# A three-layer graph network on one core: compares over rows of 342 and 513, lap loads at other units, and a softmax round whose sums, logits and penalties stand at other places

## The chip, the core and the metric

One core of a Trainium2 chip runs the whole program. Its engines work side by side and meet at semaphores: PE (TensorE, matrix products), DVE (VectorE), ACT (ScalarE), POOL (GpSimd) and SP (SyncE, which here only issues DMAs). The metric is device time in microseconds (us) for one execution, from three runs; the trace comes from one more execution under the profiler.

## The reference

A graph has 6250 nodes with 64 features and 200,000 edges sorted by their target `dst`. Three layers pass messages, and a softmax aggregation with a small perceptron follows.

```python
h = relu(layernorm(x))
for l in range(3):
    m   = relu(concat([h[dst], h[src], edge_attr]) @ msg_w[l] + msg_b[l])
    agg = segment_sum(m, dst)
    h   = relu(concat([h, agg]) @ upd_w[l] + upd_b[l])
x = x + h
h = relu(layernorm(x))
msg = relu(h[src]) + 1e-7
e   = exp(msg * t - segment_max(msg * t, dst)[dst])
w   = e / segment_sum(e, dst)[dst]
out = segment_sum(msg * w, dst) + h
x = x + relu(out @ W1 + b1) @ W2 + b2
```

## The kernel before

The edges are cut into units of 1024: two halves of the edge list, 512 edges of each, which lie as 2 x 64 features on the 128 partitions. Seven units are a lap, two laps a turn, 14 turns a round, so a round has 28 laps or 196 units. There are four rounds: one for each layer, and the softmax round.

Of a lap's seven units six are *fetched*: POOL gathers the source rows from `table` with eight indirect DMAs per unit (L531), by indices in `idx`, into one of 12 slots of `G`. The seventh unit is *dense*: its source rows are picked with products on PE. For each of 49 blocks of nodes DVE compares the differences `away` between the edges' sources and a partition's first node with the block's number (`hot`, L1070: int16 in, bf16 out, 1024 results), which gives a one-hot matrix in one of 14 buffers `oh`; PE multiplies it with three bf16 pieces of the table (`pick`, L803, six products). The 49 compares and picks are spread over the units of the lap ahead: seven per unit in the layer rounds, 10, 10, 10, 10, 9, 0, 0 in the softmax round. `away` is made once a lap by `spread` (L1062) from the indices `near`.

In a unit of a layer round PE turns the start rows `V` (L829), makes edge-attribute and gathered parts (L835, L838), turns the sums of the unit ahead (L812) and does seven picks. DVE fills the start rows along the edges with a scan (L1106), adds (`pre`, L1110), does three compares, waits for ACT's ReLU (L626), scans the sums (`sT`, L1117) and does four compares. The scans use `keep`, which tells where a new target begins. ACT copies the turned sums out and stores them.

SP issues the loads of each unit in program order: `At` (attributes) and `V`, two units ahead of PE since each has two buffers. At unit 1 of a lap it first issues the next lap's `keep`, `idx` and `near`, each behind a wait: for DVE's sums scan of the dense unit, for PE's products, and for the last spread. SP passes no wait before it is met, so what stands behind in its program waits too.

In the softmax round a unit j runs on PE as `front` of unit j + 2 (turn the messages, L886), `picks`, `back` of unit j (turn two sums, L903, which waits for DVE's scan of unit j); on ACT as `front` of unit j + 1 (logit into the one bank `psL`, L685, and penalty, L689), `middle` of unit j (exponents), `back` of unit j - 1 (copy and store the sums, L714); on DVE as `front` of unit j + 1 (maximum scan L1202, difference L1206), the compares, and `back` of unit j (L1214, L1216, L1219).

No planner sets the order; it is the order of the code in each engine's block.

## Time and profile before

| | us |
|---|---|
| median of 3 runs | 7810.91 (7801.71 to 7812.89) |
| the profiled execution | 7810.76 |
| its span, first to last instruction | 7808.9 |
| a layer round, from POOL's first gather to the last units (rows 1) | about 1735 |
| the softmax round, likewise (rows 1) | about 1809 |
| PE, DVE, ACT, POOL busy in the span | 6464.4, 5269.1, 1671.9, 5721.9 |

Busy time of POOL is that of its instructions alone; the time in which it issues stands as idle time put down to "issue". Rows by line give a group of equal instructions, its count, the time in which at least one ran, the mean of one in ns, and the idle time of the engine just ahead of them with what ended it. DVE's and PE's instructions overlap a little with the next.

### The profile page before, as it was taken

How to read it: one execution, taken by the hardware profiler on the slowest of the kernel's cores; microseconds unless marked ns; L12 is line 12 of the kernel's file. 1: busy time of each engine (PE TensorE's matmuls, PEld its weight loads, DVE VectorE, ACT ScalarE, POOL GpSimd, SP SyncE). 2: the span in 40 equal slices, each digit the busy share in tenths (PEclk: the TensorE clock that was granted, in tenths of full speed). 3: DMA queues.
4: the chain of work that ended last, by engine and by line, in shares of the span. 5: the costliest groups of instructions: out<-in, count | busy, mean ns of one | idle time of the engine just before them, and what ended most of it. 6: DMA issues, size and time to landing. Idle time of an engine off the chain costs nothing. (4 is left out here: it accounts for less than half of the span.)

```text
span 7808.9 us, 146215 instructions
## 1 busy us (share of the span) xinstructions
PE 6464.4 (83%) x45931; PEld 3676.4 (47%) x45931; DVE 5269.1 (67%) x9173; ACT 1671.9 (21%) x2928; POOL 5721.9 (73%) x5779
## 2 busy tenths in 40 slices
PE   2599999999589999999949999999986777777777
PEld 1355555555245555555525555555543444444444
DVE  6366666666356666666626666666667888888886
ACT  0011111111111111111111111111113454544453
POOL 3777777777677777777777777777766777777774
PEclk9999999999789999999969999999987888888886
DMA  8344444444244444444424444444432444444442
GB/s 340 79 106 115 108 108 109 109 109 109 55 101 110 106 115 107 109 110 109 105 50 107 109 110 107 115 109 109 108 86 85 128 131 127 130 126 131 126 133 86
DMA packets 1180192, 884.88 MB, mean 113 GB/s; under 512 B 802627, under 2 KB 954886, under 8 KB 1179462
## 3 DMA queue, kind: packets, MB, share of 16 engines
q1 hardware_dynamic: 731414, 318.56, 16.4%
q10 hardware_dynamic: 262720, 361.38, 12.8%
q0 software_dynamic: 185456, 195.90, 11.9%
q8 instruction: 502, 8.22, 0.4%
q14 instruction: 100, 0.82, 0.0%
HBM read 500.86 MB, written 374.35 MB: 112 GB/s over the span
## 5 line engine op out<-in xcount | busy, mean ns | idle before, releaser
L531 POOL DMA_INDIRECT G<-table,idx x5376 | 5302.3, 986 | 1700.5 <-issue 1646.9
L803 PE MATMUL psN<-oh,pieces 128*64 128x512 bf16 x32928 | 3796.6, 387 | 21.8 <-issue 21.8
L803 PEld LDWEIGHTS psN<-oh,pieces 128*64 128x64 bf16 x32928 | 1839.7, 112 | 1748.3 <-issue 167.8
L1070 DVE TENSOR_SCALAR oh<-away 128x1024 bf16<-128x1024 int16 x5488 | 2093.3, 439 | 178.2 <-PE psN L803 100.5
L1117 DVE TENSOR_TENSOR_SCAN sT<-keep,sT,psN 128x512 f32<-128x512 uint8 x588 | 750.2, 1276 | 559.3 <-ACT psN L626 552.8
L630 ACT ACTIVATE So<-psS 128x512 f32<-128x512 f32 x588 | 352.2, 599 | 3334.4 <-PE psS L812 3334.4
L1106 DVE TENSOR_TENSOR_SCAN afill<-keep,afill,psV 128x512 f32<-128x512 uint8 x588 | 746.8, 1270 | 470.3 <-PE psV L829 469.8
L829 PE MATMUL psV<-ident,V 128*128 128x128 f32 x2352 | 416.8, 303 | 579.8 <-DMA V<-start_rows 556.7
L838 PEld LDWEIGHTS psB<-ident,G 128*128 128x128 f32 x4032 | 569.8, 218 | 478.5 <-issue 407.9
L838 PE MATMUL psB<-ident,G 128*128 128x128 f32 x4032 | 676.9, 319 | 32.8 <-DMA G<-table,idx 32.4
L1110 DVE TENSOR_TENSOR pre<-afill,psB 128x512 f32<-128x512 f32 x504 | 346.4, 687 | 492.9 <-PE psB L838 487.9
L829 PEld LDWEIGHTS psV<-ident,V 128*128 128x128 f32 x2352 | 266.1, 149 | 858.1 <-issue 509.7
L626 ACT ACTIVATE psN<-pre 128x512 f32<-128x512 f32 x588 | 353.7, 602 | 1463.7 <-DVE pre L1110 935.8
L835 PE MATMUL psB<-At,wc 32*128 32x512 f32 x1008 | 641.0, 719 | 0.0
L903 PE MATMUL psS<-ident,sT 128*128 128x128 f32 x784 | 167.6, 345 | 395.0 <-DVE sT L1219 395.0
L812 PE MATMUL psS<-ident,sT 128*128 128x128 f32 x2364 | 429.6, 310 | 25.9 <-DVE sT L1117 25.6
L812 PEld LDWEIGHTS psS<-ident,sT 128*128 128x128 f32 x2364 | 362.5, 210 | 38.1 <-DVE sT L1117 27.9
L903 PEld LDWEIGHTS psS<-ident,sT 128*128 128x128 f32 x784 | 118.6, 211 | 478.0 <-DVE sT L1219 447.5
L1110 DVE TENSOR_TENSOR pre<-afill,psN 128x512 f32<-128x512 f32 x84 | 57.8, 688 | 397.9 <-PE psN L848 397.9
L1202 DVE TENSOR_TENSOR_SCAN big<-psV,big,pre 128x512 f32<-128x512 f32 x196 | 251.7, 1284 | 93.5 <-ACT pre L689 83.1
L1216 DVE TENSOR_TENSOR_SCAN afill<-psS,afill,big 128x512 f32<-128x512 f32 x196 | 249.9, 1275 | 0.0
L1219 DVE TENSOR_TENSOR_SCAN sT<-psS,sT,big 128x512 f32<-128x512 f32 x196 | 246.1, 1256 | 0.0
(144 smaller groups left out, 3432.7 us busy)
## 6 DMA issues: line engine op xcount, KB each, us to landing
V<-start_rows SPq DMA_DIRECT2D x1176, 128.0 KB
sums<-So ACTq DMA_DIRECT2D x1176, 128.0 KB
numden<-So ACTq DMA_DIRECT2D x392, 256.0 KB
G<-table,idx POOLq DMA_INDIRECT x5376
near<-src_rows SPq DMA_DIRECT2D x112, 512.0 KB
start_rows<-So ACTq DMA_DIRECT2D x32, 1617.0 KB, 12.2
keep<-keep_d SPq DMA_DIRECT2D x226, 224.0 KB
maxima<-big ACTq DMA_DIRECT2D x196, 256.0 KB
```

The costliest lines, as they stand in the source:

```text
L531: pool.indirect_dma_start(out=G[:, g, k, h, :], out_offset=None, in_=table, in_offset=bass.IndirectOffsetOnAxis(ap=idx[:, q, c + 2 * k + h ...
L626: nc.scalar.activation(psK[:, :], pre[:, r, :], ACT.Relu).then_inc(m_ready, 1)
L630: nc.scalar.activation(rows, psS[r][:, :].rearrange("p (k h f) -> p k h f", k=K, h=2), ACT.Copy).then_inc(so_ready, 1)
L803: ins = pe.matmul(psD[D * h:D * h + D, :], pieces[:, a, s, :], oh[:, n, h * UE:(h + 1) * UE], start=(a == 0 and s == 0), stop=False, skip_ ...
L812: ins = pe.transpose(psS[r][:, k * P:(k + 1) * P], by_k(sT[:, r, :], k), ident[:, :])
L829: ins = pe.transpose(by_k(psV[r][:, :], k), V[:, r, k].rearrange("p h f -> p (h f)"), ident[:, :])
L835: pe.matmul(psB[r][:, :], wc[:, :], At[:, r, :], start=True, stop=False)
L838: ins = pe.matmul(by_k(psB[r][:, :], k), G[:, slot(j), k].rearrange("p h f -> p (h f)"), ident[:, :], start=False, stop=(k == K - 1))
L1070: ts(oh[:, oh_at(q, a), :], away[:, q, :], float(a), None, ALU.is_equal).then_inc(oh_ready, 1)
L1106: nc.vector.tensor_tensor_scan(afill[:, r, :], kept, psV[r][:, :], afill[:, 1 - r, UE - 1:UE], ALU.mult, ALU.add).then_inc(filled, 1)
L1110: nc.vector.tensor_tensor(pre[:, r, :], afill[:, r, :], (psD if dense(j) else psB[r])[:, :], ALU.add)\
L1117: nc.vector.tensor_tensor_scan(sT[:, r, :], kept, psK[:, :], sT[:, 1 - r, UE - 1:UE], ALU.mult, ALU.add).then_inc(s_ready, 1)
```

## The change

There are three edits.

1. `near` gets 1026 columns instead of 1024. In the layer rounds `spread` reads and writes 3 rows of 342, and `hot` reads 3 rows of 342 and writes 2 rows of 513, of which PE reads 512 each. In the softmax round both work on 2 rows of 512. The softmax round begins with one more spread, since the layout differs.
2. SP loads `near` at unit 2 of a lap, `keep` at unit 3 and `idx` at the dense unit, for the lap after the next, once the last gather of this lap has landed. The softmax round's loads change likewise.
3. In the softmax round PE turns the sums of unit j - 1 at unit j, and ACT makes logit and penalty of unit j + 2 behind the exponents of unit j.

```diff
+NEAR = 2 * (UE + 1)
+AWAY = NEAR // 3 + 2
...
-        near = sb("near", [P, 2 * UE], I32)
-        away = sb("away", [P, LAPS, 2 * UE], I16)
-        oh = sb("oh", [P, OH_SLOTS, 2 * UE], BF16)
+        near = sb("near", [P, NEAR], I32)
+        away = sb("away", [P, LAPS, 3 * AWAY], I16)
+        oh = sb("oh", [P, OH_SLOTS, 2, NEAR // 2 + 1], BF16)
...
+        def near_rows(late):
+            if late:
+                return near[:, :].rearrange("p (h e) -> p h e", h=2)[:, :, 0:UE]
+            return near[:, :].rearrange("p (r e) -> p r e", r=3)
+
+        def away_rows(q, late):
+            if late:
+                return away[:, q, 0:2 * UE].rearrange("p (h e) -> p h e", h=2)
+            return away[:, q, :].rearrange("p (r e) -> p r e", r=3)[:, :, 0:NEAR // 3]
+
+        def hot_rows(n, late):
+            return oh[:, n, :, 0:UE if late else NEAR // 2]
...
-                        if j % LAP == 1:
-                            sp.wait_ge(s_ready, freed(w, 2))
+                        if j % LAP == 2:
+                            sp.wait_ge(away_ready, (l * TURNS + i) * LAPS + (q + 1))
+                            sp.sem_inc(sp_turn, 1)
+                            load_near(i * LAPS + (q + 1))
+                        if j % LAP == 3:
+                            sp.wait_ge(s_ready, freed(w, 4))
+                            sp.sem_inc(sp_turn, 1)
                             load_keep(i * LAPS + (q + 1), 1 - q)
-                            sp.wait_ge(b_ready, freed(w, 2))
-                            load_idx(i * LAPS + (q + 1), 1 - q)
-                            sp.wait_ge(away_ready, (l * TURNS + i) * LAPS + (q + 1))
-                            load_near(i * LAPS + (q + 1))
+                        if j % LAP == LAP - 1:
+                            sp.wait_ge(gathered[slot(j - 1)], (l * TURNS + i) * 128 + 128)
+                            sp.sem_inc(sp_turn, 1)
+                            load_idx(i * LAPS + (q + 2), q)
...
-                    sp.wait_ge(b_ready, done(v + LAYERS * UNITS))
-                    load_idx(i * LAPS + (q + 1), 1 - q)
-                    sp.wait_ge(away_ready, (i + LAYERS * TURNS) * LAPS + (q + 1))
+                    sp.wait_ge(away_ready, (i + LAYERS * TURNS) * LAPS + (q + 2))
+                    sp.sem_inc(sp_turn, 1)
                     load_near(i * LAPS + (q + 1))
+                    if not last:
+                        sp.wait_ge(gathered[slot(q * LAP + FETCHED - 1)], i * 128 + (LAYERS * TURNS * 128 + 128))
+                        sp.sem_inc(sp_turn, 1)
+                        load_idx(i * LAPS + (q + 2), q)
...
-                    if not (last and j == TURN - 1):
-                        front(*after(i, j))
                     middle(i, j)
+                    if not (last and j >= TURN - 2):
+                        front(*after(*after(i, j)))
                     if not (first and j == 0):
                         back(*ahead(i, j))
...
                     picks(i, j)
-                    back(i, j)
+                    if not (first and j == 0):
+                        back(*ahead(i, j))
...
-                ts(oh[:, oh_at(q, a), :], away[:, q, :], float(a), None, ALU.is_equal).then_inc(oh_ready, 1)
+                ts(hot_rows(oh_at(q, a), late), away_rows(q, late), float(a), None, ALU.is_equal).then_inc(oh_ready, 1)
```

SP, a lap's first units in a layer round. Before, all three loads stand ahead of unit 1's V:

```order
L400 ISA [waits s_ready]
L400 DMA keep<-keep_d 64x3584
...
L396 ISA [waits b_ready]
L396 DMA idx<-src 128x48
...
L404 ISA [waits away_ready]
L404 DMA near<-src_rows 128x1024
L433 ISA [waits b_ready]
L433 DMA At<-attr 32x512
L437 ISA [waits v_turned,seam_stored]
L437 DMA V<-start_rows 128x4x64
```

Now near stands ahead of unit 2's loads, keep ahead of unit 3's, and idx, behind the gathers of slot 5, ahead of the dense unit's:

```order
L421 ISA [waits away_ready]
L421 DMA near<-src_rows 128x1026
...
L417 REGISTER_ALU [waits s_ready]
L417 DMA keep<-keep_d 64x3584
...
L413 ISA [waits gathered5]
L413 DMA idx<-src 128x48
...
L455 ISA [waits b_ready]
L455 DMA At<-attr 32x512
L459 ISA [waits v_turned,seam_stored]
L459 DMA V<-start_rows 128x4x64
```

The wait for the sums scan (`s_ready`) has moved from unit 1 to unit 3, and a wait for gathers is new.

ACT, one unit in the softmax round's loop (psV1 is the logit's bank, psS1 that of an exponent, psS0 and psV0 hold turned sums). Before:

```order
L685 ACTIVATE psV1<-psN1,t_col 128x512 [waits diff_ready]
L689 ACTIVATE pre<-keep 128x512 [waits max_ready]
L697 ISA [waits max_ready]
L697 DMA maxima<-big 128x512
L700 ACTIVATE big<-big 128x512 [waits diff_ready,s_ready]
L701 ACTIVATE big<-big 128x512
L703 ACTIVATE big<-big 128x512 [waits bend_ready]
L705 ACTIVATE psS1<-big 128x512 [waits s_ready]
...
L714 ACTIVATE So<-psS0 128x4x2x64 [waits s_stored1,s_turned]
L714 ACTIVATE So<-psV0 128x4x2x64
```

Now:

```order
L723 ISA [waits max_ready]
L723 DMA maxima<-big 128x512
L726 ACTIVATE big<-big 128x512 [waits diff_ready,s_ready]
L727 ACTIVATE big<-big 128x512
L729 ACTIVATE big<-big 128x512 [waits bend_ready]
L731 ACTIVATE psS1<-big 128x512 [waits s_ready]
...
L711 ACTIVATE psV1<-psB0,t_col 128x512 [waits diff_ready]
L715 ACTIVATE pre<-keep 128x512 [waits max_ready]
L740 ACTIVATE So<-psS0 128x4x2x64 [waits s_stored1,s_turned]
L740 ACTIVATE So<-psV0 128x4x2x64
```

Logit and penalty stand behind the exponents, and they are those of one unit later than before.

PE, the first units of the softmax round (psN1 and psB0 take the messages of units 2 and 3). Before:

```order
L886 MATMUL psN1<-ident,G 128x128 [waits logit_ready,weighted_ready]
...
L903 MATMUL psS0<-ident,sT 128x128 [waits so_ready]
L903 MATMUL psS0<-ident,sT 128x128 x3
L903 MATMUL psV0<-ident,afill 128x128 x4
L883 REGISTER_ALU [waits gathered3]
L886 MATMUL psB0<-ident,G 128x128 [waits logit_ready,weighted_ready]
```

Now:

```order
L913 MATMUL psN1<-ident,G 128x128 [waits logit_ready,weighted_ready,gathered2]
...
L913 MATMUL psB0<-ident,G 128x128 [waits logit_ready,weighted_ready,gathered3]
...
L930 MATMUL psS0<-ident,sT 128x128 [waits so_ready,s_ready]
L930 MATMUL psS0<-ident,sT 128x128 x3
L930 MATMUL psV0<-ident,afill 128x128 x4
```

The first turned sums stand behind the messages of unit 3, where they stood ahead of them, with unit 1's picks (left out) in between.

## Rows read from the trace of the kernel before

**Rows 1.** Two rounds: length, busy (count) of PE, PEld, DVE, ACT, POOL; clock

```profile
2155.00:3890.00 1735.00, 1597.68 (x11392) 891.36 (x11394) 1132.21 (x1961) 231.66 (x386) 1325.91 (x1343) 0.93 0.43 109
...
5905.00:7714.00 1809.00, 1329.28 (x10466) 798.80 (x10467) 1531.66 (x2575) 883.80 (x1567) 1323.28 (x1344) 0.86 0.41 126
```

**Rows 2.** POOL by line, 2300 to 3700: count, busy us, mean ns, idle before

```profile
L531 POOL DMA_INDIRECT G<-table,idx x1085 | 1071.2, 987 | 330.7 <-issue 328.3 <-PE psB L838 1.5 <-PE psN L848 0.9
```

**Rows 3.** Two of POOL's lines, whole span: ns minimum/median/maximum, first and last start

```profile
L531 POOL DMA_INDIRECT G<-table,idx x5376: 939/947/4626, 255.0 to 7674.1; - x200
...
L581 POOL DMA_INDIRECT big<-numden,end_i x49: 941/947/1188, 7728.9 to 7789.9; - x49
```

**Rows 4.** The timeline of one unit in the second layer round: start, length, instruction

```profile
3012.11 1.16 PE L838 MATMUL psB<-ident,G 128*128 128x128 f32 x8
...
3013.10 0.64 PE L812 MATMUL psS<-ident,sT 128*128 128x128 f32 x4
...
3013.49 1.03 POOL L531 DMA_INDIRECT G<-table,idx  x1 [0.30 <-issue]
...
3013.67 4.51 PE L803 MATMUL psN<-oh,pieces 128*64 128x512 bf16 x40
...
3013.98 1.09 DVE L1070 TENSOR_SCALAR oh<-away 128x1024 bf16<-128x1024 int16 x3
...
3014.82 1.07 POOL L531 DMA_INDIRECT G<-table,idx  x1 [0.30 <-issue]
...
3016.20 0.94 POOL L531 DMA_INDIRECT G<-table,idx  x1 [0.31 <-issue]
3016.38 1.28 DVE L1117 TENSOR_TENSOR_SCAN sT<-keep,sT,psN 128x512 f32<-128x512 uint8 x1 [1.30 <-ACT psN L626]
```

**Rows 5.** DVE by line and shape, 2300 to 3700

```profile
L1070 DVE TENSOR_SCALAR oh<-away 128x1024 bf16<-128x1024 int16 x1104 | 424.7, 442 | 19.8
L1117 DVE TENSOR_TENSOR_SCAN sT<-keep,sT,psN 128x512 f32<-128x512 uint8 x158 | 201.6, 1276 | 148.2 <-ACT psN L626 148.2
...
L1110 DVE TENSOR_TENSOR pre<-afill,psB 128x512 f32<-128x512 f32 x135 | 92.8, 687 | 122.7 <-PE psB L838 120.9 <-DVE afill L1106 0.7
L1062 DVE TENSOR_SCALAR away<-near,node_f 128x1024 int16<-128x1024 int32 x22 | 16.3, 740 | 0.0
L1110 DVE TENSOR_TENSOR pre<-afill,psN 128x512 f32<-128x512 f32 x22 | 15.1, 688 | 105.9 <-PE psN L848 105.9
```

**Rows 6.** PE's turning of V by line, 2300 to 3700

```profile
L829 PE MATMUL psV<-ident,V 128*128 128x128 f32 x632 | 112.8, 305 | 97.5 <-DMA V<-start_rows 91.5 <-issue 6.0
```

**Rows 7.** The timeline at a lap's second unit, SP's queue and PE

```profile
3044.24 1.19 SPq L400 DMA_DIRECT2D keep<-keep_d  x2
...
3047.44 1.34 SPq L437 DMA_DIRECT2D V<-start_rows  x2
...
3054.13 1.11 PE L829 MATMUL psV<-ident,V 128*128 128x128 f32 x4 [3.12 <-DMA V<-start_rows]
```

**Rows 8.** DMA issues: count, KB each, us from issue to landing

```profile
out<-res SPq DMA_DIRECT2D x12, 128.0 KB, 1.7
```

**Rows 9.** PE's waits in the first layer round: us in total, times, longest

```profile
PE psB L838 <- DMA G<-table,idx: 11.8, 9, 3.0
```

**Rows 10.** POOL by line in the softmax round, 6100 to 7500

```profile
L531 POOL DMA_INDIRECT G<-table,idx x1063 | 1040.5, 979 | 361.3 <-issue 318.0 <-DMA idx<-src 41.2 <-PE psB L886 1.8
```

**Rows 11.** PE's waits in the softmax round, 6100 to 7600

```profile
PE psS L903 <- DVE sT L1219: 339.2, 142, 6.3
```

**Rows 12.** DVE by line and shape in the softmax round, 6100 to 7500

```profile
L1070 DVE TENSOR_SCALAR oh<-away 128x1024 bf16<-128x1024 int16 x1078 | 405.3, 432 | 77.0 <-PE psN L803 74.0
L1202 DVE TENSOR_TENSOR_SCAN big<-psV,big,pre 128x512 f32<-128x512 f32 x154 | 197.8, 1284 | 58.4 <-ACT pre L689 49.9
```

**Rows 13.** The timeline where a turn of the softmax round ends

```profile
6961.22 0.15 DVE L1198 COPY big<-big 128x1 f32<-128x1 f32 x1 [3.04 <-issue]
```

**Rows 14.** The chain that ended last, its first work: start, length, what

```profile
7713.61 1.12 PE psS L903 x4
```

More of the change, by code:

```diff
@@ L60 @@
 PIECES = 3
+NEAR = 2 * (UE + 1)
+AWAY = NEAR // 3 + 2
+assert NEAR % 3 == 0 and NEAR // 2 % 2 == 1
 LATE = (10, 10, 10, 10, 9, 0, 0)
@@ L270, in build @@
         pool_turn = sem("pool_turn")
+        sp_turn = sem("sp_turn")
         pe_turn = sem("pe_turn")
@@ L335, in build @@
         keep_next = keep_d[:, 1:1 + HALF].rearrange("h (l e) -> h l e", e=PAD)
-        rows_l = src_rows.rearrange("(l e) -> l e", e=2 * UE)
+        rows_l = src_rows.rearrange("(l e) -> l e", e=NEAR)
         attr_u = attr.rearrange("c (u e) -> u c e", e=UE)
@@ L443, in _ @@
             load_idx(0, 0)
+            load_idx(1, 1)
             load_near(0)
@@ L728, in _ @@
             front(0, 0)
+            front(0, 1)
             turn(0, first=True)
@@ L802, in pick @@
                     for h in range(2):
-                        ins = pe.matmul(psD[D * h:D * h + D, :], pieces[:, a, s, :], oh[:, n, h * UE:(h + 1) * UE],
+                        ins = pe.matmul(psD[D * h:D * h + D, :], pieces[:, a, s, :], oh[:, n, h, 0:UE],
                                         start=(a == 0 and s == 0), stop=False, skip_group_check=True)
@@ L906, in back, with turn @@
                 ins.then_inc(s_turned, 1)
-            def turn(i, last=False):
+            def turn(i, first=False, last=False):
                 for j in range(TURN):
@@ L917, in _ @@
             front(0, 1)
-            with pe.Fori(0, TURNS - 1) as i:
+            turn(0, first=True)
+            with pe.Fori(1, TURNS - 1) as i:
                 turn(i)
             turn(TURNS - 1, last=True)
+            back(TURNS - 1, TURN - 1)
             pe.wait_ge(mlp_loaded, 80)
@@ L1057, in tiles, with spread, hot @@
                 return a[:, c0:c0 + n].unsqueeze(2).broadcast_to([P, n, D])
-            def spread(n, q):
+            def spread(n, q, late=False):
                 dve.wait_ge(near_loaded, n * 16 + 16)
-                ts(away[:, q, :], near[:, :], node_f[:, 0:1], None, ALU.subtract).then_inc(away_ready, 1)
-            def hot(t, q, a):
+                ts(away_rows(q, late), near_rows(late), node_f[:, 0:1], None, ALU.subtract).then_inc(away_ready, 1)
+            def hot(t, q, a, late=False):
                 n = (t * LAPS + q) * NT + a
                 if a == 0:
-                    dve.wait_ge(away_ready, t * LAPS + q + 1)
+                    dve.wait_ge(away_ready, t * LAPS + q + (2 if late else 1))
                 dve.wait_ge(oh_used, freed(n, OH_SLOTS))
-                ts(oh[:, oh_at(q, a), :], away[:, q, :], float(a), None, ALU.is_equal).then_inc(oh_ready, 1)
+                ts(hot_rows(oh_at(q, a), late), away_rows(q, late), float(a), None, ALU.is_equal).then_inc(oh_ready, 1)
             def split(value, ready, count, used, n):
@@ L1227, in late_hot @@
                 for a in late_steps(x):
-                    hot(i + LAYERS * TURNS, q, a)
+                    hot(i + LAYERS * TURNS, q, a, late=True)
             def turn(i, last=False):
@@ L1236, in turn @@
                     if j % LAP == 4 and not (last and j // LAP == LAPS - 1):
-                        spread((i + LAYERS * TURNS) * LAPS + (j // LAP + 1), 1 - j // LAP)
+                        spread((i + LAYERS * TURNS) * LAPS + (j // LAP + 1), 1 - j // LAP, late=True)
+            spread(LAYERS * ALL_LAPS, 0, late=True)
+            dve.wait_ge(away_ready, LAYERS * ALL_LAPS + 2)
             for a in range(LAP, LATE[0]):
-                hot(LAYERS * TURNS, 0, a)
+                hot(LAYERS * TURNS, 0, a, late=True)
             front(0, 0)
@@ L1291 @@
     laps = src.reshape(2, ALL_LAPS, LAP, P, K)[:, :, :FETCHED].transpose(1, 3, 2, 4, 0).reshape(ALL_LAPS, -1)
-    rows = src.reshape(2, ALL_LAPS, LAP, UE)[:, :, FETCHED].transpose(1, 0, 2).reshape(ALL_LAPS, -1)
+    rows = np.zeros((ALL_LAPS, 2, NEAR // 2), np.int32)
+    rows[:, :, :UE] = src.reshape(2, ALL_LAPS, LAP, UE)[:, :, FETCHED].transpose(1, 0, 2)
+    rows = rows.reshape(ALL_LAPS, -1)
     src_seam = src[HALF - 1:]
-    src, src_rows = (np.concatenate([a, a[:1]]).reshape(-1) for a in (laps, rows))
+    src, src_rows = (np.concatenate([a, a[:2]]).reshape(-1) for a in (laps, rows))
     dst = np.full((EP,), N, np.int32)
```

## The prediction

> **What bounds the kernel now.** I began with the busy time by stage [rows 1]: a layer round takes 1735 us, and in it PE is busy for 1598, POOL for 1326 and DVE for 1132. By that PE looks like the bound, but POOL's 1326 leaves out the time in which it issues. POOL's own line [rows 2] shows 1085 gathers of 987 ns with 330.7 us idle before them, and all but 2.4 us of that is "issue": one gather every 987 + 305 = 1292 ns without a pause. A lap needs 48 gathers, so 48 x 1.292 = 62.0 us, and 28 laps make 1736 us, which is the round. POOL sets the pace of the three layer rounds.
>
> The next question is why a gather takes 987 ns. Its median over the run is 947, and the 49 gathers at the kernel's end, made while DVE does almost nothing, have the same median [rows 3]. The timeline [rows 4] shows where the rest comes from: the gathers that meet the three compares from 3013.98 on (L1070) take 1.03 and 1.07 us, the one that meets the scan L1117 takes 0.94. POOL loses its time to the compares, some 40 ns a gather on the mean.
>
> How close are the others? DVE's groups [rows 5] give 442 ns a compare; DVE waits for ACT's ReLU (148.2 us) and for PE (120.9 + 105.9 us) in a stretch of 1400 us, or 22.6 laps. PE's line of the V transposes [rows 6] has 91.5 us of waiting for V: 4.0 us once a lap. Its cause stands in the timeline [rows 7]: SP issues keep from 3044.24 on, then idx and near, then V of that unit at 3047.44 to 3048.78, and PE starts on it at 3054.13 after 3.12 us of idling. For gathers PE waits only 11.8 us in a whole round [rows 9]: PE's lap is 1598 / 28 = 57.1 us of work plus those 4.0, hardly shorter than POOL's.
>
> In the softmax round POOL makes a gather every 979 + 305 ns and also waits 41.2 us for idx, 15 times [rows 10]. PE waits 339.2 us for DVE's sums scan [rows 11], and DVE waits 77.0 us for slots that PE frees and 58.4 us for ACT's penalty [rows 12]. At a turn's end DVE sits idle for 3.04 us while its loop branches back [rows 13].
>
> **The compares in the layer rounds.** The compare keeps its 16-bit types and its 1026 results, but reads 3 rows of 342 and writes 2 rows of 513. No row shows such a shape, so the price is bounded. Below: unchanged, 442 ns. Above: one result per tick. 512 results at that rate take 687 ns (pre, rows 5). The compare of now makes 1024 in 442; if that is four per tick, as the low price suggests, 256 ticks lie between the two and one tick is (687 - 442) / 256 = 0.96 ns. An estimate for 1026 single results is then 687 + 514 x 0.96 = 1180 ns. Between the ends lies two per tick: 513 ticks, as many as pre's, so 688 ns; the nearest row of that kind, the spread (L1062, one source, 1024 results), takes 740. I take 688 and keep 740 as the dear end of this case: the compare of now beats the spread's price by far with the same count, and what sets the two apart in the code is the 16-bit source, which stays. The Trainium skill's "VectorE: DVE Perf Modes" (What auto-detection actually checks) states that packed 16-bit pairs need only type and step, while the use of both read ports also wants the outermost sizes of source and result even or equal. By that rule 3 against 2 drops the second port alone and 688 it is; no run here shows it.
>
> DVE's cost: 49 compares a lap x (688 - 442) = +12.1 us on 1132 / 28 = 40.4, so 52.5 us a lap (55.0 at 740). All of it lies beside POOL's lap as long as that is longer. Three of seven compares stand ahead of the sums scan, where DVE waits 148.2 / 22.6 = 6.6 us a lap for the ReLU; that wait hides their 21 x 0.246 = 5.2 us. Only at the unit after the dense one can PE feel them: at most 3 x 0.246 = 0.7 us a lap.
>
> POOL's gain: if one-port compares leave POOL alone as the scan does, a lap falls to 48 x (947 + 305) = 60.1 us, 1.92 us less; 28 laps give 53.8. The spread keeps equal outermost sizes and goes on disturbing: its share, by time (28 x 740 of 1372 x 442 + 28 x 740 ns), is 1.8 us. Gain: 52.0 a round, **156 us** in three. Bounds: 0, if the disturbance stays, and 161, if nothing of it does.
>
> The row says that a compare costs POOL 53.8 us / 1372 = 39 ns. The Trainium skill's "SBUF — State Buffer" (Who interferes with whom) says that a two-port DVE instruction holds the pair for its whole length and the other engine fully blocks. By that, 49 x 0.44 = 21.6 us of each lap would come back, some 1800 us in all; the trace disagrees: the gathers beside the three compares (1.09 us together, rows 4) grew by 0.12 us at most, and the sum goes by the row.
>
> **The moved loads.** near goes to the third unit of a lap, keep to the fourth, idx to the dense unit. What held SP was the wait for the dense unit's sums scan ahead of unit 1's V; keep now waits for the same scan two units later, when unit 3's V could not start yet. So PE's 4.0 us go. PE's lap becomes 57.1 + 0.7 and small waits, 58 us against POOL's 60.1: without this edit it would have been 61 to 62 and the gain would have stopped there. The edit itself gives 0. The new wait, for the lap's last gather, holds the dense unit's At and V behind it on SP. PE wants that V only after unit 5's own products, sums and picks: 1.16 + 0.64 + 4.5 = 6.3 us [rows 4]. The loads keep, idx, near, At and V took SP 4.5 us, keep alone 1.19 [rows 7], so idx, At and V are out in 3.3 at most; V then lands 1.7 us later, as a load of the same size that stands alone (out, [rows 8]), or 5.3 us later as V behind keep and near (3048.78 to 3054.13). Only idx stands ahead of it here, so I take 1.7: 5.0 us fit into 6.3. At the dear end (8.6) PE loses 2.3 us a lap, all of its margin.
>
> **The softmax round.** Its compares stay at 2 rows of 512 on either side and I cost them unchanged; nothing here reads an odd count. POOL's pace stays 1.284 us a gather, 123.3 us a turn. What can go are its 41.2 - 15 x 0.3 = 36.6 us of waits for idx: idx is now loaded as soon as the last gather that reads its buffer has landed, and not when DVE is done with a lap's first unit. That helps only if those behind POOL keep up. DVE is busy 1531.7 / 28 x 2 = 109.4 us a turn, and a turn lasts (7674.1 - 5905) / 14 = 126.4, from the round's start [rows 1] to its last gather [rows 3]: 17 us idle, of which 3.1 have to go. Sums turned one unit later free PE's compares from the scan (339.2 us of waiting), so PE frees slots 3 us sooner: most of DVE's 77.0 us goes (7.0 a turn). Logit and penalty made two ahead take most of the 58.4 (5.3 a turn). The loop's 3 us stay. A quarter of the 12.3 suffices, so I take 34 of 36.6; bounds 0 and 47, the latter with 10 us off the drain between last gather (7674.1) and last sums (7713.61, [rows 14]). One more spread at the round's start (740 ns) lies beside POOL's first eight gathers, 8 x 1.284 = 10 us; the extra idx load at the start likewise.
>
> **Sum.** The profiled execution took 7810.76 us, 1.9 around its span, and the median of the runs is 7810.91, so both serve. 7810.8 - 156 - 34 = **7621 us**.
>
> **Rivals.**
> - *PE becomes the bound.* Its margin is 2 us a lap. PE's granted clock is 0.93 in the mean in these rounds [rows 1], so some stretches run at 1.2 and not at 2.4 GHz, and idling for gathers could add to them. If PE's lap came to 61 us, a round would gain 28 us at most instead of 52: 7810.8 - 3 x 28 - 34 = 7693. For it: 57.1 is already 95% of 60.1. Against: the longest idling a lap, for V, goes. 0.14.
> - *The compares still run as before and disturb POOL.* Then 62.0 us a lap stays and only the softmax gain comes: 7777. Against it: the unequal shapes. 0.06.
> - *DVE becomes the bound.* Place: DVE's lap in the layer rounds. It decides once 40.4 + 49 x (t - 0.442) plus the dense unit's wait for PE (105.9 / 22.6 = 4.7 us, which no compare can fill) passes 62.0 us, from t = 0.79 us on. At one result a tick, 1180 ns, DVE needs 40.4 + 36.2 + 4.7 = 81.3 us a lap: 84 x 19.3 = 1620 us more, 9400 with the softmax gain. At 0.85 us it is +3.1 us a lap, about 8040. For it: no row has the shape, and the spread's 740 stands only 0.05 us under the point. Against: at two a tick every row stays under it. 0.09 in all.
>
> **How the numbers follow.** The forecast has 0.67, its own span 7580 to 7665 (softmax 0 to 47, spread and disturbance 150 to 161, PE losing some); better than that 0.04. The range 7580 to 7740 holds the forecast and nearly all of the PE case: 0.8. A measurement of this kernel tells about 0.2% from none (16 us). Faster: 0.67 + 0.04 + 0.14 + 0.06 less some 0.03 for an even balance within a rival = 0.88; same 0.03; slower 0.09.
>
> **What would show it.** Compares near 690 ns in the layer rounds; gathers at a mean of 948 to 952 ns there; a round's gathers in 1683 us; no V wait in the lap's second unit, and PE waiting for gathers instead. In the softmax round: gathers still at 980, no wait for idx, PE without the 339 us. Compares over 790 ns, gathers still near 987, or POOL waiting for PE's slots would make the prediction wrong.

## The result, and the profile after

The changed kernel takes 7601.17 us (median of 4 runs, 7597.87 to 7603.91), the kernel before 7811.9 in the same comparison. The ratio is 0.973 with a 95% interval of 0.9716 to 0.9745: faster by 2.7%, some 210 us. The forecast was 7621, so the time lies inside the range, 20 us below the centre. The profiled execution has a span of 7601.0 us (7808.9 before), 207.9 less.

The first view is the table of stages of the kernel after (length, then busy time and count of PE, PEld, DVE, ACT and POOL, the granted clock in tenths of full speed, DMA share, GB/s). The rows are the three layer rounds and the softmax round with the kernel's end; they answer to [rows 1].

```profile
254.00:1935.00 1681.00, 1565.75 (x11430) 871.01 (x11430) 1458.19 (x1968) 232.04 (x387) 1271.26 (x1345) 0.96 0.44 112
2097.00:3778.00 1681.00, 1565.99 (x11424) 871.99 (x11424) 1457.38 (x1967) 232.04 (x387) 1271.04 (x1345) 0.96 0.44 112
3940.00:5620.00 1680.00, 1560.87 (x11428) 870.96 (x11428) 1456.01 (x1966) 232.02 (x387) 1270.34 (x1344) 0.96 0.44 112
5734.00:7601.00 1867.00, 1416.96 (x10645) 822.42 (x10645) 1570.25 (x2651) 893.32 (x1596) 1375.30 (x1393) 0.84 0.40 125
```

A layer round is 55 us shorter, DVE works 1457 us in it instead of 1132, and PE's granted clock has risen from 0.93 to 0.96. POOL's gathers tell where the time went. The rows are those of the second layer round before and after, then of the softmax round after (count, minimum/median/maximum in ns, first and last start):

```profile
L531 POOL DMA_INDIRECT G<-table,idx x1344: 941/947/1392, 2155.0 to 3890.4; - x192
L557 POOL DMA_INDIRECT G<-table,idx x1344: 940/946/962, 2097.6 to 3776.9; - x192
L557 POOL DMA_INDIRECT G<-table,idx x1344: 941/947/4643, 5734.8 to 7471.7; - x192
```

In the layer round no gather takes longer than 962 ns any more, where the longest took 1392. Those longest ones met the spread and not compares alone (timeline before: start, length, instruction):

```profile
3026.55 1.39 POOL L531 DMA_INDIRECT G<-table,idx  x1 [0.30 <-issue]
3027.08 0.74 DVE L1062 TENSOR_SCALAR away<-near,node_f 128x1024 int16<-128x1024 int32 x1
```

Sorted by what they overlap in the trace, 632 of that round's 1344 gathers before met neither a compare nor the spread and took 946 ns in the mean, at most 962; 679 met compares alone and took 1019, at most 1201; 33 met the spread and took 1142, at most 1392. These 33 lost 6.5 of the round's 56 us.

By the starts of the first and the last gather of each round, the 207.9 us fall into these parts (207.7 in sum; the rest is rounding and the start):

| | before | after | gain |
|---|---|---|---|
| gathers of layer round 1 | 1734.8 | 1679.2 | 55.6 |
| gathers of layer round 2 | 1735.4 | 1679.3 | 56.1 |
| gathers of layer round 3 | 1733.7 | 1679.2 | 54.5 |
| gathers of the softmax round | 1769.3 | 1736.9 | 32.4 |
| between the rounds, three places | 165.2 + 165.0 + 115.6 | 163.5 + 163.3 + 115.4 | 3.6 |
| from the last gather to the end | 134.8 | 129.3 | 5.5 |

Next the engines beside POOL, all from 2300 to 3700 us, by line and shape (count, busy us, mean ns, idle time ahead of them and its cause). POOL and PE of the kernel after, against [rows 2, 6]:

```profile
L557 POOL DMA_INDIRECT G<-table,idx x1120 | 1058.9, 945 | 341.5 <-issue 340.5 <-PE psB L865 0.6 <-PE psN L875 0.3
...
L865 PE MATMUL psB<-ident,G 128*128 128x128 f32 x1126 | 178.2, 306 | 60.8 <-DMA G<-table,idx 60.4
...
L839 PE MATMUL psS<-ident,sT 128*128 128x128 f32 x652 | 116.5, 306 | 14.5 <-DVE sT L1147 14.5
L856 PE MATMUL psV<-ident,V 128*128 128x128 f32 x656 | 107.5, 286 | 8.6 <-issue 8.6
```

POOL still gathers without a pause, now every 945 + 305 = 1250 ns: 60.0 us a lap, 23.3 laps in this stretch. PE's waiting for V (91.5 us) is gone and it waits for gathers instead (60.4 us, 2.6 a lap). DVE after, against [rows 5]:

```profile
L1100 DVE TENSOR_SCALAR oh<-away 128x1026 bf16<-128x1026 int16 x1147 | 711.7, 682 | 20.5
L1147 DVE TENSOR_TENSOR_SCAN sT<-keep,sT,psN 128x512 f32<-128x512 uint8 x164 | 208.8, 1273 | 26.5 <-ACT psN L652 25.9
...
L1092 DVE TENSOR_SCALAR away<-near,node_f 128x1026 int16<-128x1026 int32 x23 | 29.3, 1272 | 0.0
L1140 DVE TENSOR_TENSOR pre<-afill,psN 128x512 f32<-128x512 f32 x23 | 15.8, 687 | 89.8 <-PE psN L875 89.8
```

A compare takes 682 ns. The timeline of one unit after shows POOL beside it, as [rows 4] did (start, length, instruction; engines other than these two left out):

```profile
3051.64 0.94 POOL L557 DMA_INDIRECT G<-table,idx  x1 [0.30 <-issue]
3051.78 1.87 DVE L1100 TENSOR_SCALAR oh<-away 128x1026 bf16<-128x1026 int16 x3
3052.89 0.95 POOL L557 DMA_INDIRECT G<-table,idx  x1 [0.30 <-issue]
...
3057.87 1.27 DVE L1092 TENSOR_SCALAR away<-near,node_f 128x1026 int16<-128x1026 int32 x1
3057.89 0.94 POOL L557 DMA_INDIRECT G<-table,idx  x1 [0.30 <-issue]
```

Gathers beside compares and beside the spread take 0.94 to 0.95 us; before, those beside compares took 1.03 and 1.07.

For the softmax round, 6000 to 7400 us: POOL by line, PE's longest waits (us in total, times, longest), and DVE by line, after, against [rows 10 to 12]:

```profile
L557 POOL DMA_INDIRECT G<-table,idx x1087 | 1069.3, 984 | 331.4 <-issue 329.6 <-PE psB L913 1.8
...
PE psB L913 <- DMA G<-table,idx: 89.2, 39, 4.8
PE psN L913 <- DMA G<-table,idx: 79.5, 24, 6.1
PE psS L930 <- DVE sT L1249: 73.2, 22, 5.8
...
L1100 DVE TENSOR_SCALAR oh<-away 128x1024 bf16<-128x1024 int16 x1108 | 405.9, 434 | 24.0 <-PE psN L830 23.0
L1232 DVE TENSOR_TENSOR_SCAN big<-psV,big,pre 128x512 f32<-128x512 f32 x158 | 202.9, 1284 | 8.3
L1244 DVE TENSOR_TENSOR big<-big,psB 128x512 f32<-128x512 f32 x91 | 61.7, 678 | 51.1 <-ACT psS L731 47.0 <-issue 4.0
```

The wait for idx (41.2 us) is gone from POOL, PE waits for gathers where it waited for the sums scan, and DVE's two old waits have shrunk from 77.0 and 58.4 us to 24.0 and 8.3. What is late next is ACT's exponents (51.1 us here), and POOL does not wait for it.

### The profile page after: what moved, and what is told of

Same layout as the page of the kernel before. It is cut to its first block and busy times, and to the rows that moved or that the text cites. A ratio compares the mean times of both kernels' runs of the same rounds, so it can differ in the third digit from the quotient of the medians.

```text
span 7601.0 us, 146459 instructions
## 1 busy us (share of the span) xinstructions
PE 6371.9 (84%) x45931; PEld 3595.8 (47%) x45931; DVE 6245.8 (82%) x9174; ACT 1663.8 (22%) x2928; POOL 5559.6 (73%) x5779
## 5 line engine op out<-in xcount | busy, mean ns | idle before, releaser
L557 POOL DMA_INDIRECT G<-table,idx x5376 | 5140.6, 956 | 1663.3 <-issue 1656.3
L830 PE MATMUL psN<-oh,pieces 128*64 128x512 bf16 x32928 | 3851.9, 391 | 8.8 <-DVE big L1244 8.8
L1100 DVE TENSOR_SCALAR oh<-away 128x1026 bf16<-128x1026 int16 (+1 forms) x5488 | 3059.8, 621 | 115.9 <-PE psN L830 41.2
L830 PEld LDWEIGHTS psN<-oh,pieces 128*64 128x64 bf16 x32928 | 1859.0, 112 | 1770.5 <-issue 203.7
L865 PE MATMUL psB<-ident,G 128*128 128x128 f32 x4032 | 634.3, 305 | 240.8 <-DMA G<-table,idx 239.5
L865 PEld LDWEIGHTS psB<-ident,G 128*128 128x128 f32 x4032 | 531.0, 205 | 644.3 <-DMA G<-table,idx 446.2
L856 PE MATMUL psV<-ident,V 128*128 128x128 f32 x2352 | 387.0, 287 | 279.7 <-DMA V<-start_rows 251.5
L862 PE MATMUL psB<-At,wc 32*128 32x512 f32 x1008 | 571.4, 646 | 0.0
L839 PEld LDWEIGHTS psS<-ident,sT 128*128 128x128 f32 x2364 | 352.9, 209 | 83.6 <-DVE sT L1147 59.0
L588 POOL DMA_INDIRECT nodes<-sums,end_i x147 | 153.5, 1044 | 115.1 <-DMA sums<-So 71.2
```

What stands on the lines that cost most here:

```text
L557: pool.indirect_dma_start(out=G[:, g, k, h, :], out_offset=None, in_=table, in_offset=bass.IndirectOffsetOnAxis(ap=idx[:, q, c + 2 * k + h ...
L830: ins = pe.matmul(psD[D * h:D * h + D, :], pieces[:, a, s, :], oh[:, n, h, 0:UE], start=(a == 0 and s == 0), stop=False, skip_group_check= ...
L839: ins = pe.transpose(psS[r][:, k * P:(k + 1) * P], by_k(sT[:, r, :], k), ident[:, :])
L856: ins = pe.transpose(by_k(psV[r][:, :], k), V[:, r, k].rearrange("p h f -> p (h f)"), ident[:, :])
L862: pe.matmul(psB[r][:, :], wc[:, :], At[:, r, :], start=True, stop=False)
L865: ins = pe.matmul(by_k(psB[r][:, :], k), G[:, slot(j), k].rearrange("p h f -> p (h f)"), ident[:, :], start=False, stop=(k == K - 1))
```

## The experiments

Ten kernels were timed, each beside the kernel before on the same chip. The median of before was 7817.5 us beside the first four kernels below, 7804.7 beside the next two and 7805.8 beside the last four, so ratios are compared rather than times.

### The three edits one by one

The compares alone: the kernel before with the first edit.

```diff
...
-                ts(oh[:, oh_at(q, a), :], away[:, q, :], float(a), None, ALU.is_equal).then_inc(oh_ready, 1)
+                ts(hot_rows(oh_at(q, a), late), away_rows(q, late), float(a), None, ALU.is_equal).then_inc(oh_ready, 1)
```

> The kernel before with the one-port compares alone; loads and softmax order as before. Theory (POOL is freed, but PE's lap with its wait for V comes to 57.1 + 4.0 + 0.7 = 61.8 us and takes over): gathers at 946 ns in the layer rounds, V's wait of about 4 us a lap still there, POOL now waiting for idx or slots, a layer round 1700 to 1735 us, softmax round unchanged at 1769, about 7790 us (7740 to 7811). Rival (the loads never mattered, POOL alone sets the pace): layer rounds 1679, 7645 us.

Measured: 7886.87 us, ratio 1.0089 (1.0072 to 1.0105). The expected gain did not come, and there is a loss of some 69 us. POOL from 2300 to 3700, then two of PE's lines there, of this kernel:

```profile
L547 POOL DMA_INDIRECT G<-table,idx x1097 | 1037.7, 946 | 363.3 <-issue 329.8 <-DMA idx<-src 32.0 <-PE psB L854 1.5
...
L828 PE MATMUL psS<-ident,sT 128*128 128x128 f32 x624 | 112.7, 309 | 15.2 <-DVE sT L1133 15.2
L845 PE MATMUL psV<-ident,V 128*128 128x128 f32 x621 | 111.6, 306 | 96.9 <-DMA V<-start_rows 89.2 <-issue 7.7
```

The gathers are as fast as in the kernel after (946 ns), so the compares do what they should. But POOL now runs ahead until it has to wait for idx, and PE still waits for V. One lap, from spread to spread, takes 63.0 us (3002.89 to 3065.87 on the timeline, and the mean of the 22 laps from 2300 to 3700), where before it took 62.0. It is PE's lap: between 2300 and 3700 PE waits for no gather at all here. PE's work behind the last gather grows with it: POOL's gathers of the first round take 1724 us instead of 1735, but the time from there to the next round went from 165 to 205.

The moved loads alone: the kernel before with the second edit.

```diff
-                            sp.wait_ge(s_ready, freed(w, 2))
-                            load_keep(i * LAPS + (q + 1), 1 - q)
...
+                        if j % LAP == 3:
+                            sp.wait_ge(s_ready, freed(w, 4))
+                            sp.sem_inc(sp_turn, 1)
+                            load_keep(i * LAPS + (q + 1), 1 - q)
...
```

> The kernel before with the moved loads alone. Theory (POOL-bound layer rounds, softmax held by what stands behind POOL): the V wait is gone, PE waits for gathers instead, layer rounds stay at 1735 us within 5, gathers at 987 ns; in the softmax round the idx waits are replaced by waits for slots or shrink little; 7795 to 7812 us. Rival A (PE's lap is the bound): layer rounds shorter by up to 84 x 4 us, 7500 to 7750. Rival B (the late idx load alone cost the softmax its 36 us): 7770 to 7780.

Measured: 7825.1 us, ratio 1.0009 (0.9999 to 1.0019), no change. PE's products of gathered rows and POOL, 2300 to 3700, of this kernel:

```profile
L848 PE MATMUL psB<-ident,G 128*128 128x128 f32 x1080 | 173.6, 309 | 103.4 <-DMA G<-table,idx 103.0
...
L541 POOL DMA_INDIRECT G<-table,idx x1083 | 1071.8, 990 | 330.1 <-issue 328.0 <-PE psB L848 2.1
```

The wait for V has gone and 103.0 us of waiting for gathers has come in its place; POOL at 990 ns sets the same pace as before. So each of the two edits is worth nothing or less alone, since POOL's lap and PE's lap were equally long.

The softmax order alone: the kernel before with the third edit.

```diff
...
-                    back(i, j)
+                    if not (first and j == 0):
+                        back(*ahead(i, j))
...
```

> The kernel before with the softmax order alone (sums one unit later on PE, logit and penalty two ahead on ACT). Theory (the idx waits come from DVE's lag, which the order removes): idx waits of 36.6 us in the softmax round mostly gone though idx is loaded where it was, 7770 to 7785 us. Rival (the earlier idx load is needed): 7800 to 7812 with the idx waits still there.

Measured: 7775.95 us, ratio 0.9946 (0.9929 to 0.9962), a gain of some 42 us. POOL in its softmax round, 6100 to 7400:

```profile
L531 POOL DMA_INDIRECT G<-table,idx x1010 | 993.6, 984 | 308.0 <-issue 306.1 <-DMA idx<-src 1.5 <-PE psB L887 0.3
```

idx is still loaded where it was and the wait for it is gone all the same: it came late because DVE was late.

The kernel after without the third edit:

```diff
...
-                    if not (first and j == 0):
-                        back(*ahead(i, j))
+                    back(i, j)
...
```

> The changed kernel with PE's and ACT's softmax order of before: compares and moved loads only. Theory: layer rounds at 1679 us as in the changed kernel, softmax round back at 1760 to 1770; 7630 to 7645 us. Rival (the idx load did it): 7600 to 7610. Rival (DVE's price in the layer rounds hides in something the order gave): none of these.

Measured: 7644.1 us, ratio 0.9777 (0.9761 to 0.9793). Here POOL does not wait in the softmax round either, since idx comes early, but PE does (6100 to 7400):

```profile
PE psS L929 <- DVE sT L1245: 287.4, 123, 6.3
```

The last gather starts at 7468.6, earlier than in the kernel after (7471.7), and yet the kernel ends at 7642.8: 174 us behind it instead of 129. The early load alone only lets POOL run ahead of consumers that are no faster; the order is what shortens the round.

### Why the compares alone lost

One lap's end in the kernel with the compares alone shows what closes the loop through PE and SP (timeline: start, length, instruction):

```profile
3018.33 1.27 DVE L1133 TENSOR_TENSOR_SCAN sT<-keep,sT,psN 128x512 f32<-128x512 uint8 x1
...
3019.76 1.17 SPq L416 DMA_DIRECT2D keep<-keep_d  x2
3021.13 0.44 SPq L412 DMA_DIRECT2D idx<-src  x1
3021.82 0.35 SPq L420 DMA_DIRECT2D near<-src_rows  x1
...
3023.03 1.45 SPq L453 DMA_DIRECT2D V<-start_rows  x2
...
3029.85 1.12 PE L845 MATMUL psV<-ident,V 128*128 128x128 f32 x4 [4.79 <-DMA V<-start_rows]
3030.90 2.07 PE L851 MATMUL psB<-At,wc 32*128 32x512 f32 x2
3032.90 2.07 PE L854 MATMUL psB<-ident,G 128*128 128x128 f32 x8
```

The dense unit's scan ends at 3019.60, keep follows at once, V of the second unit lands 10 us later, and PE stands still for 4.79 us. The table of stages cuts the same place into the time ahead, the wait, and the time behind it (columns as above):

```profile
3010.00:3025.00 15.00, 13.90 (x106) 7.12 (x104) 11.73 (x17) 2.40 (x4) 11.20 (x12) 1.00 0.38 94
3025.10:3029.80 4.70, 0.00 (x0) 0.00 (x0) 4.45 (x7) 0.00 (x0) 3.39 (x4) 0.92 1.01 263
3029.90:3034.90 5.00, 5.00 (x15) 3.17 (x16) 1.28 (x1) 0.00 (x0) 3.78 (x5) 0.50 0.15 37
```

While PE waits, the DMA engines are busy throughout (share 1.01, 263 GB/s against 94 ahead of it): keep, idx and near go ahead of V. And behind the idling PE's granted clock is 0.50, its lower level, so that the matmuls take 2.07 us where the same ones take 1.12 and 1.16 elsewhere: 5.0 us for 2.5 us of work at the full clock, by which the wait costs more than its own length. The kernel before shows the same at the lap of [rows 7], behind 3.12 us of idling:

```profile
3054.20:3059.00 4.80, 4.80 (x14) 2.96 (x15) 1.28 (x1) 0.00 (x0) 3.58 (x4) 0.50 0.18 40
```

Two kernels take the links apart. First, only keep moved to the fourth unit, on top of the compares:

```diff
                         if j % LAP == 1:
-                            sp.wait_ge(s_ready, freed(w, 2))
-                            load_keep(i * LAPS + (q + 1), 1 - q)
                             sp.wait_ge(b_ready, freed(w, 2))
...
+                        if j % LAP == 3:
+                            sp.wait_ge(s_ready, freed(w, 4))
+                            sp.sem_inc(sp_turn, 1)
+                            load_keep(i * LAPS + (q + 1), 1 - q)
```

> The kernel before with the new compares, and of the load edit one third: keep at the fourth unit of a lap. idx and near stay ahead of the second unit's V, the softmax round keeps its order. Theory: the new compares alone lost 69 us because PE was as full as POOL (57.4 us of work, 4.3 of waiting for V, 0.2 of other waits a lap, 61.9 in all), so PE's lap, lengthened by 1.0 us, set the time. What closes the loop is the wait for the dense unit's sums scan that keep brings ahead of V. With keep gone the wait for V goes, PE waits for gathers instead, POOL's 60.1 us set the lap: layer rounds with 1680 us of gathers, 7640 us in all (7625 to 7665). Rival: it is the transfer, V behind idx and near in the queue, 5.4 us from issue to landing. Then part of the wait stays and the layer rounds gain less: 7680 to 7800.

Measured: 7631.23 us, ratio 0.9774 (0.9758 to 0.9791), the same as with the whole load edit (0.9777 in the kernel without the softmax order). PE's line of gathered rows, 2300 to 3700:

```profile
L857 PE MATMUL psB<-ident,G 128*128 128x128 f32 x1121 | 175.2, 303 | 60.9 <-DMA G<-table,idx 60.8
```

So keep's place is all that the layer rounds need of the load edit. Second, keep left with its wait, idx put ahead of that wait and near moved to the third unit:

```diff
                         if j % LAP == 1:
+                            sp.wait_ge(b_ready, freed(w, 2))
+                            load_idx(i * LAPS + (q + 1), 1 - q)
                             sp.wait_ge(s_ready, freed(w, 2))
+                            sp.sem_inc(sp_turn, 1)
                             load_keep(i * LAPS + (q + 1), 1 - q)
...
```

> The counterpart: the kernel before with the new compares; near moved to the third unit, idx left at the second unit but ahead of the wait for the sums scan, so that only keep and its wait stand ahead of the second unit's V. Theory: keep's wait holds V still, issue and landing get shorter by what idx and near took (about 1 us to issue and some of the 5.4 us of landing): PE's lap of 63.0 falls by 1 to 2 us, POOL's 60.1 is not reached: 7710 to 7830 us, a wait for V of 2 us or more a lap. Rival, the transfer alone counts: V lands 1.7 us after its issue, the wait falls under 1 us a lap and the time is 7630 to 7690.

Measured: 7659.08 us, ratio 0.9817 (0.98 to 0.9833). The time lies in the rival's range, but not by the rival's mechanism: the wait for V is neither under 1 us a lap nor untouched.

```profile
L849 PE MATMUL psV<-ident,V 128*128 128x128 f32 x652 | 110.6, 294 | 56.3 <-DMA V<-start_rows 47.4 <-issue 8.9
```

It is 47.4 / 23.3 = 2.0 us a lap, half of what it was. One lap of this kernel, against the one of the compares alone above:

```profile
3032.98 1.19 SPq L417 DMA_DIRECT2D keep<-keep_d  x2
...
3035.07 1.36 SPq L457 DMA_DIRECT2D V<-start_rows  x2
...
3040.38 1.03 PE L849 MATMUL psV<-ident,V 128*128 128x128 f32 x4 [2.17 <-DMA V<-start_rows]
```

From keep's issue to V's it takes 2.1 us instead of 3.3, and from there to PE's start on V 5.3 instead of 6.8. The first gain, 1.2 us, is the same in every lap from 2300 to 3700. The second differs from lap to lap: over the laps in which PE waits for V it is 5.8 in the mean (4.6 to 7.8, 20 laps) instead of 6.4 (5.6 to 7.5, 22 laps). So both links count, the wait for the scan and what is queued between it and V, but how much sooner V lands is known roughly only. My size for the second link was too small: by the starts of the first two rounds the lap fell by 2.8 us, where 1 to 2 were expected. The wait makes 2.0 of them, and PE's own work fell from 58.0 to 57.0 us a lap, with its granted clock at 0.95 instead of 0.93. PE's lap comes out just above POOL's: POOL gathers without a pause, and PE's rest behind the last gather makes the time between the first two rounds 175 us, where the kernel after has 163.

### How near DVE is

One more compare of the new kind per unit in the layer rounds, on top of the kernel after:

```diff
...
+                        for k in range(1):
+                            dve.wait_ge(scrap_done[k], w + CREDIT)
+                            ts(scrap[:, k, :, 0:NEAR // 2], away_rows(tj // LAP, False), float(k), None, ALU.is_equal).then_inc(scrap_done[k], 1)
```

> The changed kernel with one more one-port compare in each unit of the layer rounds, into a tile that nobody reads: 0.6 us more of DVE a unit, 4.2 a lap. Theory (DVE's lap is 52.7 us of work plus 3.9 of waiting for the dense unit, 56.6, and with 4.2 more 60.8 against POOL's 60.0): 0.8 us a lap more, 84 x 0.8 = 67 us, 7600 to 7730. Rival (DVE is far from the bound, all of it hides): 7601.

Measured: 7691.34 us, ratio 0.9856 (0.984 to 0.9872).

The same with two more (`range(2)`):

> As the one with one more, but two more compares in each unit: 8.4 us of DVE a lap. Theory: 65.0 us a lap against 60.0, 84 x 5.0 = 420 us more, 7950 to 8100 us. Rival (the dense unit's wait is filled by the longer work ahead of it): 61.1 + a little, 84 x 1.1 = 90 us more, 7690. Rival (all hides): 7601.

Measured: 7992.78 us, ratio 1.024 (1.0223 to 1.0257). Beside the same runs of before, the kernel after with a later idx (below) took 7591.04, so the first compare cost 100 us, the second 301. PE's line of the turned sums and DVE's wait at the dense unit, 2300 to 3700, with one and with two more compares:

```profile
L841 PE MATMUL psS<-ident,sT 128*128 128x128 f32 x644 | 126.2, 325 | 72.8 <-DVE sT L1149 72.8
L1142 DVE TENSOR_TENSOR pre<-afill,psN 128x512 f32<-128x512 f32 x23 | 15.8, 688 | 82.3 <-PE psN L877 82.3
...
L841 PE MATMUL psS<-ident,sT 128*128 128x128 f32 x604 | 122.3, 331 | 139.8 <-DVE sT L1149 139.7
L1142 DVE TENSOR_TENSOR pre<-afill,psN 128x512 f32<-128x512 f32 x22 | 15.1, 687 | 67.4 <-PE psN L877 67.4
```

PE waits for DVE's scan now, and DVE waits for little but the dense unit. POOL itself does not slow down with one more compare: its gathers take 1676.8 us in each layer round, at 944 ns. DVE and PE fall behind it lap by lap, and the loss stands behind the last gather: 196 us between the first two rounds, where the kernel with the later idx has 163.

In the kernel after, a lap holds 52.7 us of DVE's work (1229.7 us of instructions from 2300 to 3700, over 23.33 laps) and some 3.9 of that wait (89.8 us). The margin to 60.0 is 3.4 us. A compare in a row costs DVE 0.62 us, since it overlaps the next a little (711.7 us for 1147 in its row above). Seven more are 4.3 us, 0.9 over the margin, 84 laps of it 76 us; 100 were measured. The next seven cost 301 / 84 = 3.6 us a lap of their 4.3. The dense unit's wait, which this sum holds at 3.9, is 82.3 / 22.9 = 3.6 us a lap with one more and 67.4 / 21.6 = 3.1 with two more. By the same sum a compare could take 3.4 / 49 = 0.07 us more, so some 0.75 us, before DVE's lap passes POOL's; this is an estimate.

The unequal rows in the softmax round too, where DVE is fuller:

```diff
 def hot_rows(n, late):
-            return oh[:, n, :, 0:UE if late else NEAR // 2]
+            return oh[:, n, :, 0:NEAR // 2]
...
```

`near_rows` and `away_rows` change likewise, so the spread has its layer-round shape here too.

> The changed kernel with the rows of 342 and 513 in the softmax round too. Theory (DVE takes over there: 109.4 + 98 x 0.24 + 1 us of work a turn, plus 3 us at the loop's end and some waits, 137 to 146 us against 124): gathers 946 ns while POOL waits for slots or idx, softmax round 170 to 310 us longer, 7770 to 7910 us. Rival (DVE's idle time absorbs it and POOL gains 57 us): 7545 us.

Measured: 7803.07 us, ratio 0.9994 (0.9984 to 1.0003) to the kernel before. POOL and DVE's compares from 6100 to 7400:

```profile
L557 POOL DMA_INDIRECT G<-table,idx x917 | 865.2, 944 | 436.1 <-issue 275.0 <-DMA idx<-src 161.1
...
L1100 DVE TENSOR_SCALAR oh<-away 128x1026 bf16<-128x1026 int16 x922 | 555.9, 680 | 0.0
```

The gathers fall to 944 ns there as well, so the compares are what disturbed them in this round too. But DVE goes from one compare to the next without a gap and POOL waits 161.1 us for idx: DVE is the bound here, and the softmax round lost all that the layer rounds had gained. Leaving that round's compares at 434 ns was right.

### The place of the idx load in the softmax round

The kernel after, with the softmax round's idx held back until the scan of the next lap's first unit:

```diff
+                        sp.wait_ge(s_ready, done(v + LAP + LAYERS * UNITS))
                         load_idx(i * LAPS + (q + 2), q)
```

> The changed kernel, but in the softmax round SP issues idx only after DVE's sums scan of the next lap's first unit, as late as in the kernel before. Theory (with the new order DVE lags less, so idx is in time): within 10 us of the changed kernel, 7601 to 7611 us. Rival (the load's place was the cure): 36 us of idx waits back, 7635 us.

Measured: 7591.04 us, ratio 0.9728 (0.9712 to 0.9744), the ratio of the kernel after. With the new order the early load is worth nothing.

No kernel tried beats the kernel after by more than a measurement tells. What would be needed is less of POOL's work, 48 gathers of 1.25 us a lap, and no run tried that.

## Why the prediction was right

**What bounds the kernel.** POOL's gathers did set the pace and still do: 1.292 us a gather before, 1.250 after, and the three layer rounds follow the product. The second half of that paragraph was too mild. I called PE's lap "hardly shorter than POOL's", and counted 57.1 + 4.0 = 61.1 us. In fact PE waited for gathers only 11.8 us in a round, 0.4 a lap [rows 9], so without them its lap would have been 62.0 - 0.4 = 61.6. I left out of the sum its waits for the sums scan (4.6 us from 2300 to 3700, in the row below) and the "issue" that stands ahead of V (6.0, [rows 6]), together 0.5 us a lap.

```profile
L812 PE MATMUL psS<-ident,sT 128*128 128x128 f32 x628 | 113.6, 309 | 4.6 <-DVE sT L1117 4.5
```

**The compares.** 688 was taken between 442 and 1180, and 682 came. The reason taken from the 16-bit types held: 1026 results in the time in which `pre` makes 512. The Trainium skill's "VectorE: DVE Perf Modes" (What auto-detection actually checks) ties the second port to the outermost sizes and the packed pairs to type and step; the trace agrees with the price, 682 ns. That POOL is left alone beside it, with gathers of at most 962 ns, is shown by the runs. DVE's lap was 52.7 us instead of 52.5, its wait for the dense unit 3.9 instead of 4.7, its wait for the ReLU 25.9 / 23.3 = 1.1 where 6.6 - 5.2 = 1.4 was worked out.

**POOL's gain.** The term was 156 us, with 0 and 161 as bounds, and 166 came, above the upper bound. Two causes. The undisturbed gather was taken at the median, 947 ns, and its mean is 945.5: 1344 x 1.5 ns = 2.0 us a round. And "the spread keeps equal outermost sizes and goes on disturbing" was wrong: its 3 rows of 342 touch each other on the source side, and by the sizes that the trace keeps of its operands the source is one run of 1026 and the target 3 rows of 342. It took 1272 ns instead of 740 and left POOL alone. By the prediction's share that is 1.8 us a round. Together 3.8, so 55.8 a round instead of 52.0, and 54.5 to 56.1 were measured. The share itself was too small. The 33 gathers that met the spread lost 6.5 us of a round before; 27 of them met compares too, and at the 73 ns that compares cost a gather in the mean these account for 2.0, so some 4.5 are the spread's (an estimate). This moves the price between spread and compares and leaves the sum as it is. The spread's own 0.5 us a lap lie in DVE's margin.

The row's price of 39 ns a compare was confirmed from the other side: with the compares alone the mean fell from 987.4 to 945.9 in the second round, 41.5 x 48 / 49 = 41 ns a compare, with the spread's share in it. A loss of a compare's whole length, 1800 us in all, did not show. Nor is it the pace of the results that decides: the spread of before made 1024 in 740 ns and slowed gathers, the new compare makes 1026 in 682 and does not. The shape is what the runs changed; whether it acts through the second port or through the bytes moved per ns, no run tells apart.

**The moved loads.** "The edit itself gives 0" was right (ratio 1.0009 alone). "Without this edit it would have been 61 to 62 and the gain would have stopped there" had the mechanism and missed its size: without it the kernel loses 69 us, since PE's lap, already 61.6, came to 63.0. Some 0.5 us of the rise are waits for the sums scan (15.2 us in 22.2 laps, 4.6 in 22.6 before), close to the 0.7 allowed for; the other 0.9 are not split further. With the edit PE's lap has 1316.1 / 23.3 = 56.4 us of work and 0.6 + 0.4 of waiting, 57.4 where 58 was said. The new wait of SP for the lap's last gather cost nothing: in the kernel after, PE has no wait for V between 2300 and 3700 at all, so the 5.0 us fitted into the 6.3. What I had not seen is that near and idx need not have moved.

**The softmax round.** 34 us was said, of a possible 36.6. 32.4 came from the gathers: the waits for idx are gone, all 36.6 us, and the gathers' mean rose from 984.7 to 988.4 ns, which gives back 1344 x 3.7 ns = 5.0. That POOL's pace would stay is what failed here, and that 32.4 lies so near to 34 is in part luck. The new order goes with the slower gathers, not the missing waits: with the order alone the mean of the round is 987.7 ns, and without the order, where POOL waits for no idx either, 984.8. Fewer gathers meet a compare or the spread than before (526 instead of 549), but these take 1048 ns in the mean instead of 1035; why is open. Turning the sums later did free PE (339.2 us of waiting in 1500 to 73.2 in 1400). The 10 us of drain that stood only in the bound came in half: the end is 5.5 us nearer to the last gather. The idx load, which the prediction named first as the reason, was not it: the order alone removed the waits, and held back again the load made no difference.

**The sum.** -156 became -166, -34 became -32, and 9 us came between and behind the rounds: 207.9 instead of 190. The two larger misses have one sign, because the small terms were put into the bounds and not into the centre; the softmax term missed the other way.

**The rivals.** PE did not become the bound, but only by the load edit: the 2 us of margin were 2.6. DVE did not either, and its condition proved good: the point of 0.79 us for falling back to before is (62.0 - 52.7 - 3.9) / 49 + 0.68 = 0.79 by the measured lap, and 14 compares too many a lap did turn the gain into a loss of 2.4%. That no compare can fill the wait for the dense unit was too strict: it fell to 3.1 us there. The compares did not run as before either: 682 ns instead of 442, with no gather beside them slowed.

## What to carry to other kernels

Before counting on a faster pacemaker, ask of each other engine whether it ever waits for it: one that hardly ever does has a lap about as long, and the edit that frees the pacemaker is worth nothing, or a loss, until that engine's own loop is cut. Cut such a loop where a queue passes a wait on a result of the last lap: what stands behind that wait, and how soon it is needed, decides, and moving the one load with the wait was enough here. An instruction that takes longer can be the better one if it leaves the pacemaker alone, as long as its engine has the time: work out that margin in us a lap first.

## What the runs showed of the hardware

- The shape of the rows sets both the price of a DVE instruction and what it costs POOL. With 1024 results in one run on either side a compare took 442 ns, and the gathers of the second layer round took 987.4 ns in the mean (the spread's share included). With 3 rows of 342 read and 2 of 513 written it took 682 ns, and the gathers took 945.5, as those do that meet nothing. Writing 2 rows of 512 from one run of 1024, as in the softmax round, kept the low price (434 ns) and the disturbance.
- Rows that touch reach the engine as one: the spread's source, 3 rows of 342 without a gap, stands in the trace as one run of 1026, its target, with gaps, as 3 rows. It went from 740 to 1272 ns for two more results, with no gather of the layer rounds slower than 962 ns.
- In the two laps shown, PE's idling of 3.1 and 4.8 us for V was followed by some 5 us at a granted clock of 0.50, the 1.2 GHz of its two levels. With the wait gone, the granted clock of a layer round rose from 0.93 to 0.96.
- What stands ahead in SP's queue cost V in issue, and less clearly in landing: with idx and near between keep and V, V was issued 1.2 us later in every lap, and PE could start on it 6.4 us after that in the mean instead of 5.8, with ranges that overlap. In the lap shown the DMA engines were at a share of 1.01 while PE waited.
